# A layer of attention and experts on one core: the last batch's chain written out, and the experts' constants made at the start

## The chip, the cores and the metric

The kernel runs on one core of a Trainium2 chip. Times are microseconds of device time; the time before is 772.94 us, the median of three runs (772.51 to 775.43). A profile is one further execution, taken by the hardware profiler.

## The reference

The input x has 8 batches of 512 tokens with 256 channels, float32. The layer does

- x = x + attention(layernorm(x)): q, k, v from one product with `w_attn`, 16 heads of 16 channels, causal softmax, a product with `w_proj`
- x = x + moe(layernorm(x)): logits of 64 experts from `router_weight`, softmax, the 8 best of each token with their weights normed to 1. Each expert takes at most its first 128 tokens, in the order of the tokens over all 4096, and drops the rest. An expert computes `silu(t @ gate) * (t @ up)` and then `@ down`, with 96 inner channels, and its rows are added to the tokens' rows with the tokens' weights.

So an expert's list of tokens is known only when the last batch has been routed.

## The kernel before

`attention` runs over the batches, `experts` over the 64 experts. Each is a block with one instruction stream per engine, ordered by hand, with semaphores between them; all engines meet between the blocks.

In `attention` a batch goes through three passes of `body(i, rep)`, which has 8 pairs of heads (p) with 5 fills of a PSUM bank (f) each. In pass i the row maxima of the scores of batch i and its exponentials are made; at fixed places (p, f) stand jobs of other batches, in the tables `JOBS` (TensorE), `ACT_AT`, `DVE_AT` (VectorE) and `POOL_AT`. An entry (name, k, off) is the k-th part of a job for batch i + off. `walk` runs the passes: -1 to 2 written out, 3 to 6 as a loop, 7 to 10 written out again. In passes 9 and 10 nothing is left but jobs: pass 9 has the tail of batch 7, pass 10 its ranks.

The jobs of the tail, in their order:
- `o` turns the attention's sums, and VectorE divides them into `y` (L776, L778). `yT` turns y (TensorE L584, ScalarE L539). `proj` multiplies by `w_proj` (L625), and VectorE adds x, loaded into `xb`, to give `x2` (L786).
- `stat2`, `aggr2` (L755, L759), `rstd2` on GpSimd (L431, L433) and `shift2` (L762) prepare the norm; `norm2` writes `row` on ScalarE (L485). `x2T` turns it, `lg` makes the logits (L635), ScalarE copies them to SBUF (L510).
- `top8`, `cut`, `choose` mark the 8 best of each token (L792, L796, L803). `ex` takes exponentials on ScalarE, `w0` to `w3` norm the weights (from L809) and write them into `row`, which SP stores to `table_d` (L356).
- `ch` turns the marks into `chosenT` (L641, L547), one row per expert. `count` is a running sum over the 512 tokens (L828). Eight `find` instructions (L833) look in the counts for the ranks 1 to 64 in one half of the partitions and 65 to 128 in the other. `keep` (L838 to L844) turns the places found into token numbers, and keeps the smallest in `first`, [128, 64].

All of TensorE's jobs write into two PSUM banks, `ps_jobs`, by turns (`BANK`): before a job, TensorE waits until the job before it on that bank was taken out. Scores have five banks of their own, and the sums one.

SP issues loads and stores in its own order: in pass 8 the second twelve experts' weights, in pass 9 `xb` of batch 7, the table of batch 6 and x2 of batch 7.

`experts` starts with constants on GpSimd (L959 to L971): an identity, `pick` that brings both halves together, and `aside`. VectorE writes `first` into the two diagonal blocks of `spread` (L1006), and one product with `pick` gives a column of 128 tokens per expert (L1107). From it comes `src_idx` (L1009). GpSimd then issues eight gathers of table rows (L979) and, for each expert, one indirect add into `acc` (L989) and one further gather. Between them an expert's rows are turned (L1138), multiplied (L1150), passed through tanh (L1081), `gated` and `hT` (L1033, L1036), projected (L1159) and weighted into `ys` (L1049, L1052). An expert's rows that the one before it also has are joined into one row (`tokens` L1117, `match` L1022).

Of the kernel before, what the change touches and what calls it, by code (L numbers as in the profile page):

```python
# [26 lines left out]
P = 128  # L27
# [74 lines left out]
def attention(nc, x, w_attn, w_proj, w_router, parts_d, acc, table_d, first, load_expert):  # L102
# [3 lines left out]
    with ExitStack() as ctx:  # L106
# [20 lines left out]
        ident = sb("ident", [P, P])  # L127
# [3 lines left out]
        zeros = sb("zeros", [P, C])  # L131
# [42 lines left out]

        s_w = sem("weights_in")
        s_passed = sem("passed")
        s_zero = sem("zeros_ready")
# [58 lines left out]
        s_rk = sem("rank_steps")  # L236

# [76 lines left out]
        def _(sp):  # L314
            def body(i, rep):
# [64 lines left out]
                if isinstance(i, int) and i == 0:  # L380
                    sp.wait_ge(s_zero, 1)
                    for n in range(3):
                        sp.dma_start(acc[N + CAP * n:N + CAP * n + CAP, :], zeros[:, :]).then_inc(s_acc, 16)
# [13 lines left out]
            walk(sp, body)  # L397
            sp.wait_ge(s_acc, 48)
# [4 lines left out]
        def _(pool):  # L403
            pool.memset(zeros[:, :], 0.0).then_inc(s_zero, 1)
# [21 lines left out]
            pool.wait_ge(s_const, 8)  # L426

# [45 lines left out]
            walk(pool, body)  # L473

        @block.scalar
        def _(act):
# [72 lines left out]
            def body(i, rep):  # L549
                for p in range(PAIRS):  # L550
                    for f in range(FP):
# [16 lines left out]
                        for name, k, off in ACT_AT.get((p, f), ()):  # L568
                            if there(rep, off):
                                take(name, k, i + off, (rep + off) % 2)  # L570

            walk(act, body)

        @block.tensor
        def _(pe):
# [69 lines left out]
            def body(i, rep):  # L645

                last = {BANK[j[2], j[3]]: (j, i - 1) for j in JOBS if there(rep - 1, j[4])}
                for p in range(PAIRS):
                    for f in range(FP):
# [6 lines left out]
                        for j in JOBS:  # L656
                            _, _, name, k, off = j
                            if j[0:2] != (p, f) or not there(rep, off):
                                continue
                            bank = BANK[name, k]  # L660
# [56 lines left out]
            walk(pe, body)  # L717

        @block.vector
        def _(dve):  # L720
# [125 lines left out]

            def body(i, rep):
                for p in range(PAIRS):
                    for f in range(FP):
# [8 lines left out]
                        for name, k, off in DVE_AT.get((p, f), ()):  # L858
# [14 lines left out]
            walk(dve, body)  # L873


def experts(nc, acc, table_d, first, wts, s_w, load_expert, out):
# [3 lines left out]
    with ExitStack() as ctx:  # L880
# [7 lines left out]
        spread = sb("spread", [P, CAP])  # L888
        coarse = sb("coarse", [P, CAP], BF16)
        fine = sb("fine", [P, CAP], BF16)  # L890
        pick = sb("pick", [P, E])
        pickb = sb("pickb", [P, E], BF16)
        ident = sb("ident2", [P, P])
        aside = sb("aside", [P, 2])
# [20 lines left out]
        s_cst = sem("consts2_ready")  # L915
        s_cf = sem("const2_fill")
        s_spr = sem("spread_ready")
# [40 lines left out]
        def _(pool):  # L958
            pool.memset(ident[:, :], 0.0).then_inc(s_cf, 1)  # L959
            pool.memset(pick[:, :], 0.0).then_inc(s_cf, 1)  # L960
            pool.memset(spread[:, :], 0.0).then_inc(s_cf, 1)
            pool.wait_ge(s_cf, 3)
            pool.affine_select(out=ident[:, :], in_=ident[:, :], compare_op=ALU.not_equal, fill=1.0, base=0,
                               pattern=[[-1, P]], channel_multiplier=1).then_inc(s_cst, 1)
            for n in range(2):
                pool.wait_ge(s_cst, n + 1)
                half = pick[HALF * n:HALF * n + HALF, :]
                pool.affine_select(out=half, in_=half, compare_op=ALU.not_equal, fill=1.0, base=0,
                                   pattern=[[-1, E]], channel_multiplier=1).then_inc(s_cst, 1)
            pool.wait_ge(s_cst, 3)  # L970
            pool.iota(aside[:, :], pattern=[[CAP, 2]], base=N + CAP, channel_multiplier=1,  # L971
                      allow_small_or_imprecise_dtypes=True).then_inc(s_cst, 1)

# [28 lines left out]
        def _(dve):  # L1002
            dve.wait_ge(s_cst, 4)

            for n in range(2):
                dve.tensor_scalar(spread[HALF * n:HALF * n + HALF, HALF * n:HALF * n + HALF],  # L1006
# [217 lines left out]
```

## Time and profile before

| | us |
|---|---|
| median of three runs | 772.94 |
| profiled execution | 777.54 |
| its span, first to last instruction | 775.8 |
| PE busy | 611.3 (79%) |
| DVE (VectorE) busy | 534.1 (69%) |
| ACT (ScalarE) busy | 385.6 (50%) |
| POOL (GpSimd) busy | 350.0 (45%) |

The profiled execution took 4.6 us longer than the median, and 1.7 us longer than its own span. Busy shares are means over stages that differ: attention fills the first 500 us, the experts' stage the last 230. PE stands for TensorE's products, PEld for its loads of weights; a float32 product stands in the trace as two of each. PEclk is the granted share of TensorE's 2.4 GHz.

### The profile page before, as it was taken

The page shows a single profiled execution, that of the slowest core. Times are in us where ns is not written, and L with a number is a line of the kernel's source. Part 1 is how long each engine was busy: PE and PEld are TensorE (multiplying, and loading weights), DVE is VectorE, ACT ScalarE, POOL GpSimd, SP SyncE. Part 2 cuts the span into 40 slices and gives each one's busy share as a digit, 9 for nine tenths or more (in the row PEclk, how much of TensorE's full clock was granted, in tenths as well). Part 3 has the DMA queues.
Part 4 walks back from the last instruction along what each step waited for, and adds up shares of the span by engine and source line. Part 5 has one row for each costly group of instructions (what it writes and reads, how often), then busy time and mean ns, then how long its engine had stood idle before and what let it go on. Part 6 is the DMA issues. An engine that isn't in the chain of part 4 may idle for free. (4 is left out here: it accounts for less than half of the span.)

```text
span 775.8 us, 15353 instructions
## 1 busy us (share of the span) xinstructions
PE 611.3 (79%) x4062; PEld 367.3 (47%) x4062; DVE 534.1 (69%) x2184; ACT 385.6 (50%) x816; POOL 350.0 (45%) x538
## 2 busy tenths in 40 slices
PE   2588899899999997999999994852588777777840
PEld 1233444446545544545546452431477655666630
DVE  1477667678889987889989992477277565655530
ACT  2225675576775684676685773521133333333310
POOL 3504343252352351352352431200587888888870
PEclk9967999899999999899999997875599999999985
DMA  3445517228228138128136117530289888855547
GB/s 112 117 129 155 139 47 199 57 89 211 92 84 219 64 108 198 64 84 218 65 114 162 63 37 210 173 126 34 83 201 212 184 186 186 187 93 92 97 66 226
DMA packets 74813, 100.52 MB, mean 130 GB/s; under 512 B 8800, under 2 KB 69216, under 8 KB 71520
## 3 DMA queue, kind: packets, MB, share of 16 engines
q1 hardware_dynamic: 61488, 77.36, 35.1%
q0 software_dynamic: 12288, 18.88, 14.1%
q10 hardware_dynamic: 944, 3.21, 1.3%
q8 instruction: 37, 0.61, 0.3%
q14 instruction: 56, 0.46, 0.2%
HBM read 68.22 MB, written 35.00 MB: 133 GB/s over the span
## 5 line engine op out<-in xcount | busy, mean ns | idle before, releaser
L855 DVE CUSTOM_DVE_ANT_0 junk<-ps_max,causal 128x512 bf16<-128x512 f32 (+3 forms) x512 | 225.8, 484 | 42.6 <-PE ps_max L680 41.3
L449 POOL TENSOR_SCALAR_AFFINE_SELECT pT<-pT 128x256 f32<-128x256 f32 (+1 forms) x320 | 116.4, 372 | 236.2 <-ACT pT L567 233.7
L567 ACT ACTIVATE pT<-ps_exp 128x512 f32<-128x512 f32 x320 | 179.8, 593 | 81.7 <-PE ps_exp L696 80.8
L680 PE MATMUL ps_max<-Ks,Qs 96*128 96x512 bf16 (+3 forms) x512 | 128.5, 316 | 16.6 <-DMA Qs<-parts_d 8.2
L696 PE MATMUL ps_exp<-Qs,Ks 99*128 99x512 bf16 (+3 forms) x512 | 125.3, 308 | 8.3 <-DMA Qs<-npT 7.1
L989 POOL DMA_INDIRECT acc_d<-ys,dst_idx x64 | 101.5, 1586 | 26.3 <-issue 18.4
L711 PE MATMUL ps_pv<-pT,Va 128*32 128x512 f32 (+3 forms) x1024 | 98.4, 456 | 2.6 <-ACT oT L501 2.6
L680 PEld LDWEIGHTS ps_max<-Ks,Qs 96*128 96x128 bf16 x512 | 44.0, 100 | 117.1 <-DVE rowmax L855 50.3
L979 POOL DMA_INDIRECT xe<-table_d,src_idx x64 | 63.3, 989 | 21.0 <-issue 15.2
L1150 PE MATMUL ps_h<-xeT,expert_weights 128*96 128x128 f32 x512 | 71.1, 284 | 0.0
L1033 DVE SCALAR_TENSOR_TENSOR gated<-th,ps_h 96x128 f32<-96x128 f32 x64 | 18.1, 283 | 72.5 <-ACT th L1081 72.5
L696 PEld LDWEIGHTS ps_exp<-Qs,Ks 99*128 99x128 bf16 x512 | 44.3, 99 | 38.6 <-ACT pT L567 14.5
L598 PE MATMUL ps_job<-xnT,wqkv 128*128 128x512 f32 x128 | 61.5, 617 | 0.8 <-ACT xnT L515 0.8
L1138 PE MATMUL ps_x<-ident,xe 128*128 128x128 f32 x128 | 30.9, 325 | 38.8 <-DMA xe<-table_d,src_idx 38.8
L1150 PEld LDWEIGHTS ps_h<-xeT,expert_weights 128*96 128x96 f32 x512 | 60.6, 169 | 0.1
L465 POOL TENSOR_TENSOR part<-rest,part 128x512 bf16<-128x512 f32 x32 | 36.9, 1157 | 40.5 <-ACT part L522 38.9
L1074 ACT ACTIVATE xeT<-ps_x 128x256 f32<-128x256 f32 x64 | 24.5, 383 | 59.5 <-PE ps_x L1138 59.2
L1138 PEld LDWEIGHTS ps_x<-ident,xe 128*128 128x128 f32 x128 | 21.9, 204 | 57.0 <-DMA xe<-table_d,src_idx 55.4
L833 DVE FIND_INDEX8 found<-count 128x8 uint32<-128x576 f32 x64 | 47.7, 751 | 0.0
L1081 ACT ACTIVATE th<-ps_h 96x128 f32<-96x128 f32 x64 | 17.5, 274 | 53.4 <-PE ps_h L1150 53.4
L1088 ACT ACTIVATE joined<-ps_joint 128x256 f32<-128x256 f32 x63 | 24.2, 384 | 39.6 <-PE ps_joint L1127 39.6
L625 PE MATMUL ps_job<-wp,yT 128*128 128x256 f32 x128 | 34.4, 416 | 11.6 <-DVE x L786 11.6
(114 smaller groups left out, 976.0 us busy)
## 6 DMA issues: line engine op xcount, KB each, us to landing
parts_d<-part SPq DMA_DIRECT2D x96, 128.0 KB
Ks<-parts_d SPq DMA_DIRECT2D x16, 384.0 KB, 4.3
Qs<-parts_d SPq DMA_DIRECT2D x16, 384.0 KB, 5.3
expert_weights<-in_L_ffn_gate_proj_dram SPq DMA_DIRECT2D x64, 96.0 KB, 2.7
expert_weights<-in_L_ffn_up_proj_dram SPq DMA_DIRECT2D x64, 96.0 KB, 2.8
expert_weights<-in_L_ffn_down_proj_dram SPq DMA_DIRECT2D x64, 96.0 KB, 3.2
table_d<-row SPq DMA_DIRECT2D x8, 640.0 KB, 3.1
xa<-in_L_attn_x_dram SPq DMA_DIRECT2D x8, 512.0 KB, 6.7
```

Source lines behind the costliest of these rows:

```text
L449: pool.affine_select(out=diag, in_=diag, compare_op=ALU.is_ge, fill=0.0, base=0, pattern=[[0, blocks], [1, P]], channel_multiplier=-1)\
L567: act.activation(dst, src, ACT.Exp, scale=SCALE).then_inc(s_exp, 1)
L598: mm = pe.matmul(ps_job[:, :], wqkv[:, a, c:c + P], xnT[:, a, :], start=(a == 0), stop=(a == CC - 1))
L680: mm = pe.matmul(ps_max[n % MBANKS][:, at:at + w], Qs[par][0:KROWS, h, P * qb:P * qb + P], Ks[par][0:KROWS, h, 0:w], start=True, stop=True)
L696: mm = pe.matmul(ps_exp[n % 2][:, at:at + w], Ks[par][0:MROWS, h, P * kb:P * kb + P], Qs[par][0:MROWS, h, P * kb:T], start=True, stop=True)
L711: mm = pe.matmul(ps_pv[32 * j:32 * j + 32, P * kb:T], Va[par][:, kb, h, :], pT[:, h % (2 * GH), at:at + T - P * kb], start=(kb == 0), stop ...
L833: dve.max_index(found[:, 8 * k:8 * k + 8], ranks[:, 8 * k:8 * k + 8], count[:, :]).then_inc(s_rk, 1)
L855: dve.tensor_tensor_reduce(junk[:, o:o + w], ps_max[n % MBANKS][:, at:at + w], causal[:, T - w:T], 1.0, 0.0, ALU.add, ALU.max, rowmax[:, q ...
L979: pool.indirect_dma_start(out=xe[:, e % RING, :], out_offset=None, in_=table_d, in_offset=bass.IndirectOffsetOnAxis(ap=src_idx[:, e:e + 1] ...
L989: pool.indirect_dma_start(out=acc, out_offset=bass.IndirectOffsetOnAxis(ap=dst_idx[:, e:e + 1], axis=0), in_=ys[:, e % YRING, :], in_offse ...
L1138: mm = pe.transpose(ps_x[n][:, CAP * j:CAP * j + CAP], rows[:, j, :], ident[:, :])
L1150: mm = pe.matmul(ps_h[n][0:I, CAP * m:CAP * m + CAP], wts[:, at, 2 * I * m + I * j:2 * I * m + I * j + I], xeT[:, n, j, :], start=(j == 0) ...
```

## The change

- The last two passes are gone. Each engine has instead a written-out tail for batch 7. Its jobs use the banks of the scores too, which are free by then: y turned into `ps_max[0]` and `ps_max[1]`, the projections into `ps_exp`, the turned norm into `ps_max[2]` and `ps_max[0]`, the logits into `ps_max[1]` and `ps_exp[0]`.
- The chain runs by halves of 256 tokens: x2 and its statistics, logits, top 8 to choice, the turned marks and the running sum. Top 8, cut, choice and exponentials read the logits in PSUM.
- The running sum, the searches and `keep` of batch 6 stand between `aggr2` of batch 7 and its choice. Batch 6's turned marks are made in the tail, behind the first half of y.
- In pass 8 VectorE does `o 3` ahead of `choose`.
- The weights of batch 7 come ahead of its searches. `keep` of batch 7 writes `spread` itself, in two halves.
- The identity of `attention` is used by `experts` too. `pick` and `aside` are made at GpSimd's start. `spread` takes the place of `zeros`: it is cleared at the start and stored to the accumulators' spare rows.

The core of the diff:

```diff
-            for i in range(B - 1, B + 3):
+            for i in range(B - 1, B + 1):
                 body(i, i)
...
             walk(sp, body)
+            sp.wait_ge(s_x2, 2 * (B - 1))
+            sp.dma_start(xb[:, :, :], x_v[B - 1]).then_inc(s_xb, 16)
+            sp.wait_ge(s_top, 15 * (B - 1))
+            sp.dma_start(table_v[B - 2], row[:, :, :]).then_inc(s_rowst, 16)
+            sp.wait_ge(s_x2, 2 * B)
+            sp.dma_start(acc_v[B - 1], x2[:, :, :]).then_inc(s_x2st, 16)
+            sp.wait_ge(s_topk, 18)
+            sp.dma_start(table_v[B - 1], row[:, :, :]).then_inc(s_rowst, 16)
...
             walk(act, body)
+            b = B - 1
+            for k in range(2):
+                act.wait_ge(s_yT_mm, 2 * b + k + 1)
+                act.activation(yT[:, :, 2 * P * k:2 * P * k + 2 * P],
+                               ps_max[k][:, :].rearrange("p (a t) -> p a t", a=CC), ACT.Copy).then_inc(s_yT, 1)
+            take("ch", 0, b - 1, None)
+            for t in range(TT):
+                take("norm2", t, b, None)
...
+            exps(0)
+            act.wait_ge(s_rk, RANK_STEPS * (b - 1) + RANK_0 + 1)
+            for k in range(2):
+                act.wait_ge(s_ch_mm, B + k)
+                act.activation(chosenT[:, 2 * P * k:2 * P * k + 2 * P],
+                               ps_jobs[k][:, :].bitcast(BF16)[:, 2 * P * k:2 * P * k + 2 * P],
+                               ACT.Copy).then_inc(s_ch, 1)
+            exps(1)
...
             walk(pe, body)
+            b = B - 1
...
+            pe.wait_ge(s_exp, NF * B)
+            pe.wait_ge(s_max, MAXIMA * B)
+            transposed(0, y, s_y, s_yT_mm, ps_max[0])
+            pe.wait_ge(s_top, 15 * (b - 1) + 11)
+            for t in range(TT):
+                mm = pe.transpose(ps_jobs[0][:, :].bitcast(BF16)[:, P * t:P * t + P],
+                                  chosen[:, t, :, :].rearrange("p r e -> p (r e)"), identb[:, :])
+            mm.then_inc(s_ch_mm, 1)
+            transposed(1, y, s_y, s_yT_mm, ps_max[1])
+            for k in range(2):
+                pe.wait_ge(s_yT, 2 * b + k + 1)
+                for t in (2 * k, 2 * k + 1):
+                    for a in range(CC):
+                        mm = pe.matmul(ps_exp[k][:, C * (t % 2):C * (t % 2) + C], yT[:, a, P * t:P * t + P],
+                                       wp[:, a, :], start=(a == 0), stop=(a == CC - 1))
+                mm.then_inc(s_pr_mm, 1)
...
+            def last_rank():
...
+                    dve.tensor_tensor_scan(count[:, T // 2 * n:T // 2 * n + T // 2], chosenT[:, T // 2 * n:T // 2 * n + T // 2],
+                                           chosenT[:, T // 2 * n:T // 2 * n + T // 2],
+                                           count[:, T // 2 - 1:T // 2] if n else chosen_before[:, 0:1],
+                                           ALU.add, ALU.max).then_inc(s_scan, 1)
+                weights()
+                dve.wait_ge(s_scan, 2)
+                for k in range(FINDS):
+                    dve.max_index(found[:, 8 * k:8 * k + 8], ranks[:, 8 * k:8 * k + 8], count[:, :]).then_inc(s_rk, 1)
...
+                for n in range(2):
+                    rows = slice(HALF * n, HALF * n + HALF)
+                    dve.scalar_tensor_tensor(out=spread[rows, rows], in0=first[rows, :], scalar=float(N - 2 * T),
+                                             in1=moved[rows, :], op0=ALU.add, op1=ALU.min).then_inc(s_spread, 1)
...
+                x2_half(0)
+                x2_half(1)
+                norm_step("aggr2", 0, b)
+                rank("count", 0, b - 1)
+                norm_step("shift2", 0, b)
+                for k in range(FINDS):
+                    rank("find", k, b - 1)
+                rank("keep", 0, b - 1)
+                for k in range(2):
+                    log = ps_logits[k][:, 0:2 * E].rearrange("p (t e) -> p t e", e=E)
+                    at = slice(2 * k, 2 * k + 2)
+                    dve.wait_ge(s_lg_mm, B + k)
+                    for t in range(2):
+                        dve.max(top[:, 2 * k + t, :], log[:, t, :]).then_inc(s_topk, 1)
...
+                    for r in range(2):
+                        dve.tensor_tensor(chosen[:, at, r, :], log, cut[:, at, :], ALU.not_equal).then_inc(s_topk, 1)
+                last_rank()
...
-                        for name, k, off in DVE_AT.get((p, f), ()):
+                        jobs = DVE_AT.get((p, f), ())
+                        if isinstance(i, int) and i == B and (p, f) == (7, 1):
+                            jobs = (jobs[0], jobs[2], jobs[1])
+                        for name, k, off in jobs:
...
         @block.vector
         def _(dve):
-            dve.wait_ge(s_cst, 4)
-
-            for n in range(2):
-                dve.tensor_scalar(spread[HALF * n:HALF * n + HALF, HALF * n:HALF * n + HALF],
-                                  first[HALF * n:HALF * n + HALF, :], float(N - T), None, ALU.add).then_inc(s_spr, 1)
             dve.wait_ge(s_idx_mm, 1)
```

## Rows read from the trace of the kernel before

**Rows 1.** Busy by stretch: bounds, length, PE, PEld, DVE, ACT, POOL, PEclk, DMA, GB/s.

```profile
506.00:507.00 1.00, 0.59 (x4) 0.35 (x4) 0.97 (x5) 0.09 (x1) 0.00 (x0) 0.57 0.67 199
512.00:513.00 1.00, 1.00 (x3) 0.46 (x2) 0.00 (x0) 0.00 (x0) 0.00 (x0) 0.52 0.21 68
...
560.00:561.00 1.00, 1.00 (x7) 1.00 (x7) 0.00 (x0) 0.00 (x0) 0.06 (x1) 0.63 0.71 213
...
580.00:640.00 60.00, 47.03 (x320) 38.57 (x318) 38.51 (x144) 20.34 (x61) 48.53 (x38) 1.00 0.90 193
```

**Rows 2.** Timeline, GpSimd, first gather and add: start, us, engine, line, operation [idle before <-releaser].

```profile
546.92 1.30 POOL L979 DMA_INDIRECT xe<-table_d,src_idx  x1 [1.82 <-DVE src_idx L1009]
...
560.94 1.62 POOL L989 DMA_INDIRECT acc_d<-ys,dst_idx  x1 [3.95 <-DVE ys L1049]
```

**Rows 3.** Timeline from 512 to 560 us, shift2 to the last first_token.

```profile
520.29 0.16 DVE L762 SCALAR_TENSOR_TENSOR shift<-mv,rstd 128x4 f32<-128x4 f32 x1 [1.55 <-POOL rstd L433]
...
524.69 3.65 PE L635 MATMUL ps_job<-wr,xn2T 128*128 128x64 f32 x16 [0.84 <-ACT xn2T L543]
...
528.85 0.61 DVE L792 MAX8 top<-logit 128x8 f32<-128x64 f32 x4 [4.75 <-ACT logit L510]
...
530.54 0.76 DVE L803 TENSOR_TENSOR chosen<-logit,cut 128x256 bf16<-128x256 f32 x2
...
531.96 0.40 DVE L809 TENSOR_TENSOR wts<-ex,chosen 128x256 f32<-128x256 f32 x1
...
534.85 1.28 DVE L828 TENSOR_TENSOR_SCAN count<-chosenT,chosen_before 128x512 f32<-128x512 bf16 x1
...
542.74 0.22 DVE L844 SCALAR_TENSOR_TENSOR first_token<-first_token,moved 128x64 f32<-128x64 f32 x1
```

**Rows 4.** Timeline from 500 to 518 us, the last o to the statistics.

```profile
504.00 0.66 PE L616 MATMUL ps_job<-ident,oT 128*128 128x128 f32 x4 [0.60 <-DVE y L778]
...
506.23 0.59 PE L641 MATMUL ps_job<-identb,chosen 128*128 128x128 bf16 x4 [1.57 <-DVE chosen L803]
506.29 0.42 DVE L778 TENSOR_TENSOR y<-ps_job,rsum 128x256 f32<-128x256 f32 x1
506.62 0.43 SPq L351 DMA_DIRECT2D xb<-in_L_attn_x_dram  x1
...
509.51 3.67 PE L625 MATMUL ps_job<-wp,yT 128*128 128x256 f32 x8
509.99 0.23 DVE L844 SCALAR_TENSOR_TENSOR first_token<-first_token,moved 128x64 f32<-128x64 f32 x1
513.32 0.69 DVE L786 TENSOR_TENSOR x<-ps_job,xb 128x512 f32<-128x512 f32 x1 [3.10 <-PE ps_job L625]
...
514.06 1.99 PE L625 MATMUL ps_job<-wp,yT 128*128 128x256 f32 x8 [0.88 <-DVE x L786]
...
516.92 1.41 DVE L755 BATCH_NORM_STATS2 stats<-x 128x6 f32<-128x256 f32 x4
```

**Rows 5.** Timeline from 462 to 466 us: half of y turned, batch 6.

```profile
464.37 0.66 PE L584 MATMUL ps_job<-ident,y 128*128 128x128 f32 x4 [0.73 <-ACT chosenT L547]
```

**Rows 6.** The tile xb from 470 to 530 us, its two loads.

```profile
DMA to landing us min/median/max: 3.4/3.8/4.1
```

**Rows 7.** Timeline from 512 to 560 us, the experts' constants.

```profile
543.26 0.20 POOL L959 MEMSET ident<- 128x128 f32 x1 [23.01 <-POOLq L106]
...
545.13 0.41 DVE L1006 TENSOR_SCALAR spread<-first_token 64x64 f32<-64x64 f32 x2 [2.17 <-POOL aside L971]
```

**Rows 8.** Timeline from 0 to 16 us, GpSimd's first norm.

```profile
9.39 0.24 POOL L431 TENSOR_SCALAR ve<-mv 128x4 f32<-128x4 f32 x1 [3.51 <-DVE mv L759]
```

**Rows 9.** The page's DMA issues: out<-in, queue, count, KB, median us to landing.

```profile
xb<-in_L_attn_x_dram SPq DMA_DIRECT2D x8, 512.0 KB, 7.7
```

**Rows 10.** The chain that ended last, two experts in a row: start, us, what.

```profile
555.60 0.40 PE ps_idx L1117 x2
...
559.08 0.40 PE ps_idx L1117 x2
```

More of the change, by code:

```diff
@@ L126, in attention @@
         wr = sb("wr", [P, CC, E])
-        ident = sb("ident", [P, P])
+        first = sb("first_token", [P, HALF])
         identb = sb("identb", [P, P], BF16)
@@ L717, in _, with transposed @@
             walk(pe, body)
+            b = B - 1
+            def transposed(k, src, ready, done, bank):
+                pe.wait_ge(ready, TT * b + 2 * k + 2)
+                turned(bank, src, k).then_inc(done, 1)
+            pe.wait_ge(s_exp, NF * B)
[14 more added lines that the diff above has]
+                mm.then_inc(s_pr_mm, 1)
+            for k in range(2):
+                transposed(k, row, s_row, s_x2T_mm, ps_x2T[k])
+            for k in range(2):
+                pe.wait_ge(s_x2T, 2 * b + k + 1)
+                for t in (2 * k, 2 * k + 1):
+                    for a in range(CC):
+                        mm = pe.matmul(ps_logits[k][:, E * (t % 2):E * (t % 2) + E], xn2T[:, a, P * t:P * t + P],
+                                       wr[:, a, :], start=(a == 0), stop=(a == CC - 1))
+                mm.then_inc(s_lg_mm, 1)
+            pe.wait_ge(s_ch, b)
+            for k in range(2):
+                pe.wait_ge(s_topk, 7 * k + 7)
+                for t in (2 * k, 2 * k + 1):
+                    mm = pe.transpose(ps_jobs[k][:, :].bitcast(BF16)[:, P * t:P * t + P],
+                                      chosen[:, t, :, :].rearrange("p r e -> p (r e)"), identb[:, :])
+                mm.then_inc(s_ch_mm, 1)
         @block.vector
@@ L873, in _, with experts @@
             walk(dve, body)
-def experts(nc, acc, table_d, first, wts, s_w, load_expert, out):
+            tail()
+def experts(nc, acc, table_d, ident, spread, pick, aside, wts, s_w, load_expert, out):
     RING = 12
@@ L1184, in layer_kernel @@
     with ExitStack() as ctx:
-        first = ctx.enter_context(nc.sbuf_tensor("first_token", [P, HALF], F32))
+        ident = ctx.enter_context(nc.sbuf_tensor("ident", [P, P], F32))
+        spread = ctx.enter_context(nc.sbuf_tensor("spread", [P, CAP], F32))
+        pick = ctx.enter_context(nc.sbuf_tensor("pick", [P, E], F32))
+        aside = ctx.enter_context(nc.sbuf_tensor("aside", [P, 2], F32))
         s_w = [ctx.enter_context(nc.semaphore(f"expert_weights_in{k}")) for k in range(WRING)]
@@ L1193, in load_expert @@
             sp.dma_start(wts[0:I, k, 4 * I:WROW], down[e]).then_inc(s_w[k], 16)
-        attention(nc, x, w_attn, w_proj, w_router, parts_d, acc, table_d, first, load_expert)
-        experts(nc, acc, table_d, first, wts, s_w, load_expert, out)
+        attention(nc, x, w_attn, w_proj, w_router, parts_d, acc, table_d, ident, spread, pick, aside, load_expert)
+        experts(nc, acc, table_d, ident, spread, pick, aside, wts, s_w, load_expert, out)
 _INS = ["L0_attn_x", "L0_attn_w_attn", "L0_attn_w_proj", "L0_ffn_router_weight", "L0_ffn_gate_proj",
```

106 lines of the change are left out of this document (79 added, 27 removed).

## The prediction

> **What bounds the kernel now.** I read first the stretch view, because the last batch's chain has nothing beside it and an average over the run says nothing of it. In the experts' stage GpSimd is the busy engine: between 580 and 640 us it is busy 48.53 of 60 us with 38 instructions, 19 pairs of one gather and one add, 3.16 us a pair [rows 1]. The timeline shows that its first add starts at 560.94 after 3.95 us of idle time that the first weighted rows (`ys`) ended, and that the first gather started at 546.92 [rows 2]. From there the stage is a queue of 64 pairs: whatever moves the first gather moves the end by as much, as long as the 14.02 us between the two and the pairs stay what they are. So the question is when `src_idx` is ready.
>
> Before it stands a chain without cover, from about 504 us: y of batch 7, its turning, projection, norm, logits, choice, ranks, then the experts' constants. I cut it in three: A, up to the start of `shift2` at 520.29; B, from there to the end of the last `first_token` at 542.74 + 0.22 = 542.96, 22.67 us; C, from there to the first gather, 3.96 us [rows 2, 3].
>
> **A, up to shift2.** The reader sees in the timeline that TensorE ends the last o at 504.00 + 0.66 = 504.66 and then stands for 1.57 us until VectorE has `chosen` of batch 6, at 506.23; only behind that batch's `chosenT` does it turn y, because both use one bank [rows 4]. After the change:
> - y's first half is turned at 504.66, in that pause (0.66 at full clock [rows 5]). It costs nothing; the pause covers it, and without it 0.66 would be added.
> - VectorE does `o 3` ahead of `choose`. The two fill the same time, whose end is the last y's, 506.29 + 0.42 = 506.71 [rows 4]; now `chosen` ends there. Its transposes start some 0.15 later (as before: 506.23 after an end near 506.08), 506.86, and take 0.59 [rows 4]: 507.45. The second half of y follows them in TensorE's order: 0.66, 508.11. This is a wait added: behind it in TensorE's queue stand both projections, and the chain waits for those. Its price is in these times.
> - The projections no longer wait for a bank that VectorE must empty (0.88 us before the second half [rows 4]). At full clock a half takes 1.99 [rows 4]: 510.1 and 512.1. The first add needs xb, issued at 506.62 with 3.4 to 4.1 us to landing [rows 4, 6], 510.0 to 510.7, and VectorE, which ends its old work at 509.99 + 0.23 [rows 4]: so it runs by 510.7, and with its two of the four statistics (0.69 + 0.04 + 0.71 [rows 4]) ends by 512.15. The second add starts at 512.25 and with its statistics ends at 513.69.
> - From the end of the statistics (516.92 + 1.41 = 518.33) to `shift2` the trace has 1.96 us, GpSimd's power among them [rows 3, 4]. The scan of batch 6 (1.28 [rows 3]) is put into that time; without cover it would cost 1.28. So `shift2` starts at 515.65: 4.64 us earlier.
>
> All this holds for TensorE at 2.4 GHz. Before, the granted clock fell to 1.2 GHz within the microsecond at 506, after the pauses, and came back near 513 [rows 1]; the first projection took 3.67 there [rows 4]. With that again y's second half takes 1.3 and the first projection ends at 512.45, the second at 514.45, `shift2` starts at 518.0: 2.3 us gained. If the second is slow too, 0.6. I take full clock: the pause of 1.57 us is now broken by 0.66 us of work, and what follows runs without stops.
>
> The Trainium skill, "TensorE: Matmul & The Clock Gate", Part 1 (The HAM clock gate), says that a throttled array is the default and that activity is what releases it, and that the point at which it does differs from run to run. By that rule full clock is likelier than before, yet not safe, and executions of one kernel may differ by the 2.3 us between the two cases.
>
> **B, shift2 to the ranks.** Counted from `shift2`:
> - Eight searches and the closing operations take 542.96 - 536.13 (end of the scan) = 6.83 [rows 3]. Batch 6's come first, from 0.1 to 6.93. Before, only part of them lay in this idle time; the last, with the closing, came behind the logits.
> - The norms, turnings and logits run under them. Both halves' logits were in PSUM at 524.69 + 3.65 = 528.34, shift + 8.05 [rows 3]; the first half, with half of the 3.65, near 6.2. The search thus covers the first half and outlasts it by 0.7: here VectorE becomes the bound. The copy of logits (528.34 to 528.85, 0.51) is gone.
> - Top 8, cut, maximum and choice took from 528.85 to 530.54 + 0.76 = 531.30, 2.45 for four tiles [rows 3]. A half is 1.23 and, with a second set of waits, 1.45 (1.23 to 1.9 are the ends: all shared, or nothing but the columns saved). Two halves: 6.93 to 9.83. `chosen` now comes 1.2 us earlier than before (11.01), and the closing of batch 6, which ran until 534.85, stands ahead of it.
> - The scan by halves: 0.69 each (half of 1.28 and an overhead). The first ends at 10.5, the second waits for its transposes and copy (half of 0.59, half of 0.60 and the hand-overs, 0.95 in all) and ends at 11.5.
> - The weights now stand ahead of the searches: four instructions, the dearest 0.40 [rows 3], at most 1.6: 13.1. The store of the table, issued there, has all the searches as cover.
> - Eight searches, then one copy and one addition less, and two halves for one write: 6.7. End 19.8.
> - Twelve operations now read logits from PSUM. A product of 256 columns takes 0.42 from PSUM and 0.40 from SBUF [rows 3, 4]: 0.02 each, 0.25 together. End 20.05; gain 22.67 - 20.05 = 2.6. The ends are 0 (halves that save nothing) and 3.6.
>
> The Trainium skill, "VectorE: DVE Perf Modes", section on the TRN2 errata, gives an operation from PSUM a fixed part of 120 cycles against 58 from SBUF at 0.96 GHz. By that estimate the twelve would cost 0.78 us and not 0.25, and the forecast would be half a microsecond later; the two rows bear out only a third of it.
>
> **C, to the first gather.** GpSimd began its constants 0.30 after the last rank and the halves of `spread` followed them, ending at 545.13 + 0.41 = 545.54; the gather came 1.38 later [rows 2, 7]. Constants and halves leave: 0.30 + 1.38 = 1.68 remain of 3.96, gain 2.3. The constants now stand at GpSimd's start, where it idles 3.51 us before its first norm at 9.39 [rows 8]. The same instructions took from 543.26 to about 545.1, 1.9, without the identity less: covered, and if that idle time were gone at most 1.9 would return. The zero stores now repeat a 128-column tile: three transfers early in the run, which nothing waits for until the end; 0, and at worst a fraction of a microsecond in batch 0.
>
> **Sum.** 4.6 + 2.6 + 2.3 = 9.5 us, against the profiled execution's 777.54 (span 775.8 and 1.7 around it), so 768.0 there. That execution is 4.6 above the median of the runs, 772.94; the gain is taken off the median: 763.4.
>
> **Rivals.**
> 1. The clock falls again in the gap. For: it did, and the pause before `chosen` stays. Against: that pause is now shorter by the turned half. 2.3 + 2.6 + 2.3 = 7.2: 765.7.
> 2. xb binds. The load stands behind the second lot of expert weights in the queue. Its median over all batches is 7.7 us [rows 9]: landing at 514.3, `shift2` at 514.3 + 2 x 1.44 + 1.96 = 519.15, gain 1.1 in A, 6.0 in all: 766.9. Against: this very load landed within 4.1.
> 3. The halves and the early searches do not do what they say: VectorE, in order, has the same work, and B gives nothing. 6.9: 766.0.
> 4. The end does not move, the first add waiting for something other than `ys`: 772.9. Against: its idle time names `ys`.
> 5. The other side: TensorE stays at 1.2 GHz in the experts' stage. There one expert took 559.08 - 555.60 = 3.48 us [rows 10], 0.32 more than a pair on GpSimd; the stage would be bound by TensorE. Over 64 experts that is 20 us, less the gain: 784. It decides from 30 such experts on (9.5 / 0.32). Against: the clock came back near 560.7 [rows 1], and a bound TensorE is a busy one.
>
> **How the numbers follow.** Forecast 0.48, rivals in order 0.30, 0.07, 0.08, 0.04, 0.03. The forecast alone spans 761.5 to 765, by the ends of B and C. From 760.5, for the ends of B and a phase of the clock that helps in the first expert, to 768.5, which takes in rivals 1 to 3. A change of 0.5% is 3.9 us, about what a measurement of this kernel can tell from none: the first four cases are faster by more, but for a few hundredths at their ends: 0.89; within it 0.08; slower 0.03.
>
> **What would show it.** In the changed trace: y's first turning before batch 6's `chosen`; projections of 2 us a half without idle time between (or 3.7, rival 1); the adds waiting for projections and not xb; `shift2` about 4.6 us earlier; eight searches right behind it and no idle VectorE until the second `chosen`; some 20 us to the end of `spread`; the gather 1.7 us behind that; 14 us to the first add. I am wrong where one of these is off by a microsecond or more, or where the pairs behind the first add take other than 3.16.

## The result, and the profile after

The changed kernel takes 766.59 us, the median of 14 runs (763.81 to 769.69), against 773.8 for the kernel before in 14 runs beside it (768.8 to 777.57). The ratio is 0.9893, with a 95% interval of 0.987 to 0.9916: faster by 7.2 us by the medians, by some 8 by the ratio. The forecast was 763.4 and a gain of 9.5; the range, 760.5 to 768.5, holds the time.

The profiled execution of the changed kernel has a span of 767.9 us (before 775.8). I measure the tail from K, the end of VectorE's last `first_token` of batch 5, the last old work ahead of the tail: 510.22 before, 509.18 after. That difference of 1.04 us arises ahead of the last o, from whose end to K it is 5.56 us in both, and counts as difference between executions (in the runs below K lies between 504.63 and 511.21, but for weights_late, which changes what stands ahead of K and has 491.80).

| from | to | before | after | gain | forecast |
|---|---|---|---|---|---|
| K | `shift2` | 10.07 | 7.85 | 2.22 | 4.64 |
| `shift2` | end of the ranks (after: of `spread`) | 22.67 | 19.64 | 3.03 | 2.6 |
| there | first gather | 3.96 | 1.57 | 2.39 | 2.3 |

Together 7.64 of 9.5. The first part missed; the other two came as worked out, within half a microsecond.

The timeline of the kernel after, first part (start, us, engine, line, operation, [idle before <-releaser]; it answers [rows 4]):

```profile
503.46 0.60 PE L639 MATMUL ps_max<-ident,y 128*128 128x128 f32 x4
...
504.10 1.65 SPq L1349 DMA_DIRECT2D expert_weights<-in_L_ffn_down_proj_dram  x1
...
505.73 0.40 PE L786 MATMUL ps_job<-identb,chosen 128*128 128x128 bf16 x4 [1.67 <-DVE chosen L898]
...
506.40 3.62 PE L794 MATMUL ps_exp<-wp,yT 128*128 128x256 f32 x16
...
507.21 0.43 SPq L406 DMA_DIRECT2D xb<-in_L_attn_x_dram  x1
...
508.95 0.23 DVE L939 SCALAR_TENSOR_TENSOR first_token<-first_token,moved 128x64 f32<-128x64 f32 x1
511.40 0.69 DVE L993 TENSOR_TENSOR x<-ps_exp,xb 128x512 f32<-128x512 f32 x1 [2.22 <-DMA xb<-in_L_attn_x_dram]
...
514.29 0.38 DVE L854 BATCH_NORM_AGGREGATE mv<-stats 128x2 f32<-128x6 f32 x4
514.59 1.25 DVE L923 TENSOR_TENSOR_SCAN count<-chosenT,chosen_before 128x512 f32<-128x512 bf16 x1
514.76 1.10 POOL L456 TENSOR_SCALAR ve<-mv 128x4 f32<-128x4 f32 x1 [20.21 <-DVE mv L854]
515.95 1.05 POOL L458 TENSOR_TENSOR rstd<-ve,minus_half 128x4 f32<-128x4 f32 x1
517.03 0.16 DVE L857 SCALAR_TENSOR_TENSOR shift<-mv,rstd 128x4 f32<-128x4 f32 x1 [1.19 <-POOL rstd L458]
```

The reader is to see three things. The first half of y is turned ahead of the marks, and both projections run in one piece of 3.62 us, at full clock. They end at 510.02, but the first add starts only at 511.40, after 2.22 us of idle time that ends with xb. And `ve` of GpSimd takes 1.10 us beside the running sum of VectorE, and ends 0.02 us after it; its median over the 16 in the trace is 0.23.

The rest of the chain, same view (it answers [rows 2, 3]):

```profile
520.32 1.88 PE L803 MATMUL ps_max<-wr,xn2T 128*128 128x64 f32 x8
...
522.27 0.75 DVE L928 FIND_INDEX8 found<-count 128x8 uint32<-128x576 f32 x1
...
523.81 0.36 DVE L1012 MAX8 top<-ps_max 128x8 f32<-128x64 f32 x2
...
527.59 0.75 DVE L963 TENSOR_TENSOR_SCAN count<-chosenT,count 128x256 f32<-128x256 bf16 x1 [0.25 <-ACT chosenT L624]
528.26 0.40 DVE L946 TENSOR_TENSOR wts<-ex,chosen 128x256 f32<-128x256 f32 x1
...
536.20 0.47 DVE L981 SCALAR_TENSOR_TENSOR spread<-first_token,moved 64x64 f32<-64x64 f32 x2
...
538.24 1.30 POOL L1139 DMA_INDIRECT xe<-table_d,src_idx  x1 [21.25 <-DVE src_idx L1164]
...
552.21 1.62 POOL L1149 DMA_INDIRECT acc_d<-ys,dst_idx  x1 [3.90 <-DVE ys L1204]
```

The logits of the first half are in PSUM at 522.20, while VectorE still searches for batch 6 and goes on without a wait: VectorE is the bound here, as forecast. From the gather to the first add it is 13.97 (before 14.02). The first add came 8.73 us earlier and the last one 8.16 (747.50 against 755.66), as the 64 adds took 195.29 us from first to last against 194.72; over all the runs this is 194.68 to 196.26.

### The profile page after: what moved, and what is told of

Read it like the earlier page. It is cut to its first block and busy times, and to the rows that moved or that the text cites. A ratio compares the mean times of both kernels' runs of the same rounds, so it can differ in the third digit from the quotient of the medians.

```text
span 767.9 us, 15338 instructions
## 1 busy us (share of the span) xinstructions
PE 608.3 (79%) x4062; PEld 366.0 (48%) x4062; DVE 534.7 (70%) x2186; ACT 384.0 (50%) x816; POOL 350.3 (46%) x535
## 5 line engine op out<-in xcount | busy, mean ns | idle before, releaser
L865 DVE TENSOR_TENSOR rest<-ps_job,part 128x512 f32<-128x512 f32 x32 | 22.1, 691 | 29.3 <-ACT part L545 25.2
L1033 DVE DVE_READ_ACCUMULATOR2_ANT rowmax<- 128x1 f32 x512 | 41.8, 82 | 0.0
```

What stands on the lines that cost most here:

```text
L1033: dve.tensor_tensor_reduce(junk[:, o:o + w], ps_max[n % MBANKS][:, at:at + w], causal[:, T - w:T], 1.0, 0.0, ALU.add, ALU.max, rowmax[:, q ...
```

## The experiments

Each compares its own trace by distances from K or from `shift2`, since whole times of single executions differ by several microseconds. "xb_early" and the like are the names of the runs.

**xb_early: the late load.** SP issues xb of batch 7 ahead of the second lot of weights.

```diff
+                    sp.wait_ge(s_x2, 2 * (B - 1))
+                    sp.dma_start(xb[:, :, :], x_v[B - 1]).then_inc(s_xb, 16)
                     sp.wait_ge(s_sT, NF * (B - 1))
                     for e in range(WRING // 2, WRING):
                         load_expert(sp, e)
...
             walk(sp, body)
-            sp.wait_ge(s_x2, 2 * (B - 1))
-            sp.dma_start(xb[:, :, :], x_v[B - 1]).then_inc(s_xb, 16)
```

> One edit to the changed kernel: SP issues the load of the last xb ahead of the second twelve experts' weights, not behind them. Theory (the load was late and bound the chain: issued at 507.21, landed near 511.35, VectorE waited 2.22 us): VectorE adds x as soon as it has ended its old work, shift2 starts near 11.3 us after the end of the last o (13.4 in the changed kernel, 15.6 before), the rest is the same, and the run is about 2.1 us shorter than the changed kernel, near 764.5 if the kernel before shows 773.8. Rival (the wait only covers something as late, TensorE's projections or VectorE's own queue): shift2 stays at 13 us or more and the time within half a microsecond of the changed kernel. In both, GpSimd's addition of eps beside VectorE's scan still takes about 1.1 us.

```profile
508.11 0.69 DVE L993 TENSOR_TENSOR x<-ps_exp,xb 128x512 f32<-128x512 f32 x1
...
513.74 0.16 DVE L857 SCALAR_TENSOR_TENSOR shift<-mv,rstd 128x4 f32<-128x4 f32 x1 [1.19 <-POOL rstd L458]
```

The first add starts at 508.11, as VectorE's old work ends (K, 508.15), without a wait; `shift2` starts at 513.74, K + 5.59 against K + 7.85: 2.26 us, the whole wait. Time 766.27 us, ratio 0.9885 (0.9832 to 0.9938): two microseconds can't be told from the changed kernel by the runs' times, but they can in the trace.

**scan_early: the running sum beside GpSimd.** Batch 6's running sum goes ahead of the adds, into the wait for xb.

```diff
+                rank("count", 0, b - 1)
                 x2_half(0)
                 x2_half(1)
                 norm_step("aggr2", 0, b)
-                rank("count", 0, b - 1)
                 norm_step("shift2", 0, b)
```

> One edit to the changed kernel: VectorE's running sum of batch 6 stands ahead of the last batch's x2, in the wait for xb, and no longer beside GpSimd's two instructions. Theory (the scan holds GpSimd up: its addition of eps ended 0.02 us after the scan did): the addition takes 0.23 us again and not 1.10, and from the first aggr2 to shift2 it is 1.93 us and not 2.74; shift2 comes 0.8 earlier against the x2. Rival (GpSimd is slow there for another reason, its first work after 20 us of idle time): it stays at 1.1 and 2.74. The load of xb is left where it was, so this is also a second look at how late it is issued and lands: if the late issue is this kernel's own, VectorE waits again by 1 us or more.

Its timeline:

```profile
504.67 1.28 DVE L923 TENSOR_TENSOR_SCAN count<-chosenT,chosen_before 128x512 f32<-128x512 bf16 x1
506.92 0.69 DVE L993 TENSOR_TENSOR x<-ps_exp,xb 128x512 f32<-128x512 f32 x1 [0.97 <-DMA xb<-in_L_attn_x_dram]
...
510.28 0.23 POOL L456 TENSOR_SCALAR ve<-mv 128x4 f32<-128x4 f32 x1 [20.28 <-DVE mv L854]
```

`ve` is back at 0.23, and from the first `aggr2` to `shift2` it is 1.86 instead of 2.74. `shift2` starts at K + 7.04, 0.81 earlier. So the sum does hold GpSimd's instruction; why, the next three runs tell.

**xb_early_scan_later.** With xb early, VectorE waits for `ve` before the running sum (one line, `dve.wait_ge(s_ve2, B)`, ahead of it).

> The run with xb early, and VectorE waits for GpSimd's addition of eps before it begins the running sum, which then runs beside GpSimd's power alone. Theory (the scan holds up what GpSimd reads or writes while it runs, and the addition is nearly all that, the power mostly arithmetic): the addition takes 0.23 us, the power stays near 1.05 and at most waits for the scan's end; from the first aggr2 to shift2 2.1 to 2.4 us, not 2.74. Rival (any GpSimd instruction beside the scan stands still until it ends): the power takes 2.2 us or more and shift2 comes 3.2 us or more after the first aggr2.

```profile
513.38 0.23 POOL L456 TENSOR_SCALAR ve<-mv 128x4 f32<-128x4 f32 x1 [17.95 <-DVE mv L854]
513.69 2.08 POOL L458 TENSOR_TENSOR rstd<-ve,minus_half 128x4 f32<-128x4 f32 x1
```

Now `ve` is free and the power behind it takes 2.08 instead of 1.05: it starts 0.05 after the sum (513.64) and ends 0.85 after the sum's end. From `aggr2` to `shift2` it is 2.89, worse than 2.74. Neither range was met: both figures lie well above the theory's (1.05, and 2.1 to 2.4) and somewhat under the rival's (2.2 and 3.2 or more). The rival is the nearer one: whichever instruction meets the sum is held by it, though of the power's 1.05 about 0.2 had passed when the sum ended.

**xb_early_find_early.** With xb early, one of the eight searches of batch 6 stands between the running sum and `shift2`, beside the power.

> Two edits to the changed kernel: xb is loaded ahead of the second twelve experts' weights, and the first of batch 6's eight searches stands between the running sum and shift2, where VectorE waited 1.2 us for GpSimd. Theory (VectorE's work bounds the way from aggr2 to spread, so work put into that wait shortens it by its length): against the run with xb early alone, shift2 stays at 5.6 us after VectorE's old work, and the end of spread moves from 24.7 to 24.0 after it; against the changed kernel 3.0 us in all, the run near 0.985 of the kernel before. Rival (the search beside GpSimd's power holds that up as the scan does): shift2 comes 0.3 to 0.7 later and the gain of 0.7 is gone.

```profile
510.95 1.05 POOL L458 TENSOR_TENSOR rstd<-ve,minus_half 128x4 f32<-128x4 f32 x1
510.96 0.75 DVE L928 FIND_INDEX8 found<-count 128x8 uint32<-128x576 f32 x1
512.03 0.16 DVE L857 SCALAR_TENSOR_TENSOR shift<-mv,rstd 128x4 f32<-128x4 f32 x1 [0.32 <-POOL rstd L458]
```

A search that starts 0.01 after the power doesn't lengthen it (1.05); what a search that starts first would do, this run does not show. The wait ahead of `shift2` falls from 1.19 to 0.32, and from `shift2` to the end of `spread` it is 18.91 instead of 19.64. In this execution the granted clock had fallen (below), so its distance from K says nothing. Time 764.13, ratio 0.9871 (0.9838 to 0.9904).

**scan_mixed: what holds GpSimd.** A search runs over one input, `count`; the running sum has two, and both are `chosenT` in SBUF. With xb early, the sum reads one of its two inputs from the PSUM bank of the turned marks.

```diff
-                rank("count", 0, b - 1)
+                turned_marks = ps_jobs[0][:, :].bitcast(BF16)[:, 0:T]
...
+                dve.tensor_tensor_scan(count[:, 0:T], chosenT[:, :], turned_marks, chosen_before[:, 0:1],
+                                       ALU.add, ALU.max).then_inc(s_rk, 1)
```

> xb of batch 7 is loaded ahead of the second lot of weights, as in the run xb_early, and the running sum of batch 6 reads one of its two inputs from the PSUM bank that holds the turned marks, instead of both from SBUF. Theory (the two engines share a port, taken by a VectorE operation with two SBUF inputs): with one SBUF input GpSimd is not held; `ve` takes 0.23 us beside the sum, the power 1.05, first aggr2 to shift2 1.93 instead of 2.74, and shift2 starts at K + 4.8 (xb_early: K + 5.59; K is the end of batch 5's last first_token). Rival (a running sum holds GpSimd whatever it reads): `ve` 1.10, 2.74, K + 5.6. Second rival: the sum itself becomes longer from PSUM (over 1.55 us) and shift2 waits for VectorE: between 1.93 and 2.7. The time: about 0.8 us under xb_early by the theory, ratio near 0.988; the runs can tell it from the kernel before, not from the changed kernel.

```profile
511.02 1.25 DVE L1005 TENSOR_TENSOR_SCAN count<-chosenT,chosen_before,ps_job 128x512 f32<-128x512 bf16 x1
511.19 0.23 POOL L456 TENSOR_SCALAR ve<-mv 128x4 f32<-128x4 f32 x1 [19.03 <-DVE mv L854]
511.50 1.05 POOL L458 TENSOR_TENSOR rstd<-ve,minus_half 128x4 f32<-128x4 f32 x1
512.58 0.16 DVE L857 SCALAR_TENSOR_TENSOR shift<-mv,rstd 128x4 f32<-128x4 f32 x1 [0.31 <-POOL rstd L458]
```

The same sum, as long as before and at the same place, no longer holds GpSimd: 0.23, 1.05, and 1.86 from `aggr2` to `shift2`. So what holds GpSimd is the two inputs in SBUF, not the sum as such. `shift2` stands at K + 5.78 and not at K + 4.8, since the projections took 4.47 at a fallen clock (0.50 from 503 to 506) and the adds waited 0.94 for them; the last run below, at full clock, has K + 4.71. Time 764.94, ratio 0.9872 (0.984 to 0.9904).

The Trainium skill, "SBUF — State Buffer", section "SBUF: two separate sides", has this as a rule: VectorE and GpSimd share a pair of ports under an exclusive lock, and a VectorE operation with two SBUF inputs that starts first holds off a GpSimd operation that reads SBUF until it ends. The traces agree on who is held (1.10 and 2.08 beside the sum from SBUF, 0.23 and 1.05 beside the sum from PSUM), though the power was not held for the whole of the sum. The rule spoke against a part of this change, and the prediction did not weigh it.

**pause_open: rival 1.** The first half of y is turned behind batch 6's marks (the call `transposed(0, y, ...)` moves below `mm.then_inc(s_ch_mm, 1)`).

> One edit to the changed kernel: the first half of y is turned behind batch 6's marks, so TensorE's pause before them is left open, 2.1 us with nothing in it. Theory (turning y in the pause keeps the clock up): the granted clock falls to 1.2 GHz near the pause as it did before the change, a half of the projection takes near 3.7 us and not 1.8, and the second x2 waits for TensorE and comes 1.1 to 2.7 us later. Rival (the clock would have stayed up anyway): both halves take 1.8 to 2.0 us, they end near 511.5, and the second x2 still waits for nothing but VectorE.

Its stretches (columns as in [rows 1]):

```profile
506.00:507.00 1.00, 0.00 (x0) 0.00 (x0) 0.97 (x4) 0.90 (x4) 0.00 (x0) 0.81 0.76 215
507.00:508.00 1.00, 0.15 (x2) 0.18 (x3) 1.00 (x5) 0.00 (x0) 0.00 (x0) 0.50 0.70 195
...
510.00:513.00 3.00, 3.00 (x8) 2.44 (x8) 1.15 (x6) 1.09 (x2) 0.00 (x0) 0.50 0.85 304
```

With the pause left open (2.19 us without TensorE) the clock falls to 1.2 GHz and both projections take 5.42 together. The second add starts 0.7 later from K than in the changed kernel. I had expected 1.1 to 2.7; but the changed kernel's own adds were already late for xb, and that hides the rest. This is one execution. The kernel before and consts_alone, which leave the pause open too, also ran the first projection at the lower clock (3.67 and 3.46 for one half). Of the eleven executions traced here that fill the pause, the changed kernel's included, nine ran both projections in 3.62, and two, xb_early_find_early and scan_mixed, in 4.58 and 4.47 with the clock at 0.50 for some 3 us. So the fall is rarer with the turned half in the pause, but it still comes.

**search_late: batch 6's searches in idle time.** The eight searches and `keep` of batch 6 go behind the choice of batch 7, ahead of `last_rank`.

> One edit to the changed kernel: batch 6's eight searches and keep stand behind the last batch's choice, not ahead of it. Theory (from shift2 to the ranks VectorE is the bound, and the part's gain is the idle time it fills while norms and logits run): VectorE idles some 5 us until the first logits, and the end of spread moves from 19.6 to near 24.6 us after shift2. Rival (the searches only stand in the logits' way, since they outlast them by 1.6 us): the choice comes 1.6 us earlier and the end of spread moves by less than 2 us.

```profile
518.31 0.36 DVE L1009 MAX8 top<-ps_max 128x8 f32<-128x64 f32 x2 [5.05 <-PE ps_max L803]
```

VectorE stands idle for 5.05 us before the first top 8, and from `shift2` to the end of `spread` it is 25.06 instead of 19.64. The place of the searches is worth 5.4 us, more than the whole gain of that part.

**whole_choice: the halves.** Top 8 to choice, marks, exponentials and running sum of batch 7 over all four tiles at once, the weights ahead of the sum; the rest as changed.

```diff
-                for k in range(2):
-                    log = ps_logits[k][:, 0:2 * E].rearrange("p (t e) -> p t e", e=E)
...
+                log = ps_logits[0][:, 0:TT * E].rearrange("p (t e) -> p t e", e=E)
+                dve.wait_ge(s_lg_mm, B + 1)
+                for t in range(TT):
+                    dve.max(top[:, t, :], log[:, t, :]).then_inc(s_topk, 1)
```

> The changed kernel with the last batch's choice, exponentials, turned marks and running sum of all 512 tokens at once, the weights ahead of the sum; x2 and its statistics stay in halves. Theory (VectorE's work is the bound, and halves only fill the time in which marks are turned and exponentials made): the end of spread moves from 19.6 to about 20.1 us after shift2, 19.9 to 20.6. Rival (the halves carry a real overlap of logits, choice and sum): 21 us or more. Second rival (the doubled fixed costs of the halves eat it): 19.6 or less.

From `shift2` to the end of `spread` it is 20.18: the halves are worth 0.54 us. Two of its lines give a price for logits in PSUM:

```profile
520.20 0.62 DVE L997 MAX8 top<-ps_max 128x8 f32<-128x64 f32 x4
...
521.86 0.76 DVE L1006 TENSOR_TENSOR chosen<-ps_max,cut 128x256 bf16<-128x256 f32 x2
```

Against 0.61 and 0.76 from SBUF [rows 3]: reading PSUM cost 0.01 and 0.00 here, over six operations.

**consts_alone: the constants.** The kernel before, with only the experts' constants and the cleared `spread` made at GpSimd's start and the identity shared.

> The kernel before with one part of the change alone: identity, pick, aside and the cleared spread are made at GpSimd's start and kept, and nothing is made between the blocks; the last two passes and VectorE's two writes into spread stay. Theory: from the end of the last first_token to the first gather 0.30 + 0.41 + 1.38 = 2.1 us, not 3.96, and the first norm on GpSimd starts at 9.4 us as before, so 1.9 us of gain. Rival (the time between the blocks is the engines' meeting, or the constants come back at the start): 3 us or more, or the first norm later by over half a microsecond.

From the last `first_token` (540.14) to the gather (542.21) it is 2.07 us instead of 3.96: 1.89 gained, without a cost at the start, where GpSimd still idles 2.42 us before its first norm at 9.23 (after 2.55, before 3.51 [rows 8]). The other half microsecond of this part is left for writing `spread` in `keep`, which no run has alone.

**code_120 and code_200: the long issue.** In the changed kernel xb is issued 3.59 us after the last o ends (before 1.96 [rows 4]), 1.63 us later. Of this 1.22 is one issue of weights that takes 1.65 instead of 0.43; the rest is that the lot of 36 began 0.45 later against the last o (in pause_open and consts_alone, where no long issue stands late in the lot, xb is issued 2.30 and 2.22 after the last o). The trace's view of the DMA queues has a second entry beside the data queue in just that stretch, from 504 to 506:

```profile
q1 hardware_dynamic: 367, 0.26, 46.4%
q8 instruction: 1, 0.02, 3.5%
```

In the kernel before this load comes between 512 and 514, with xb landed; in pause_open between 508 and 510, in the time in which xb took 5.6 to land. Over all fourteen traces 22 loads of q8, 16 KB each, fall into a lot of weights, and beside each stands an issue of 1.05 to 2.13 us. A second queue of instructions, q14, brings loads of 8 KB; those some 3 us into the first lot stand beside issues of 0.79 at most. To see whose instructions these are, I put 120 and 200 waits, all long satisfied, into TensorE's stream, in its idle time at 472.

```diff
+                            if name == "proj" and k == 1 and isinstance(i, int) and i == B:
+                                for _ in range(120):
+                                    pe.wait_ge(s_exp, 1)
```

> The changed kernel with 120 more waits in TensorE's stream, all satisfied long before, put where it stands idle for 11.5 us (from 471.8, ahead of batch 6's second projection); nothing else. K is the end of batch 5's last first_token. Theory: the one SP issue of 1.2 to 1.8 us near K - 5 stands beside a load of 16 KB of instructions (queue q8), and that queue carries TensorE's instructions, so the load comes at a fixed count of them. With 120 more, the load and the long issue come 8 to 15 us earlier, between K - 19 and K - 10, and no issue between K - 6 and the issue of xb exceeds 0.5 us; xb is issued about as late as before, since the long issue still lies in the same row of 36. Rival: the loads belong to another engine, or to time and traffic: load and long issue stay within 1.5 us of K - 5. TensorE's idle time covers the waits (at most 60 ns each, 7 us).

> The same with 200 waits. Theory: the load comes before or at the very start of the second lot of weights (K - 26 to K - 18), the lot is issued without a long issue but for the one that stood at its start already, xb is issued 2.0 to 2.6 us after the last o ends (3.59 in the changed kernel, 1.96 before the change), and the first add of the residual waits 0.6 to 1.2 instead of 2.22. Rival: load and long issue stay near K - 5 and the wait is 2.2 again.

The long issue starts at K - 5.08 in the changed kernel, at K - 6.46 with 120 and at K - 11.21 with 200, each time beside its load (in the microsecond from 502, and from 495). With 120 that is within the rival's bound, and hardly farther than without added waits: in the eight other runs of the changed order without added waits that have it, it stands at K - 4.44 to K - 6.25. With 200 it lies 5 us outside. That speaks for TensorE's instructions, but it is one execution, and the load ahead of it went the other way, from K - 36.8 in the changed kernel to K - 34.3 with 120 and K - 33.5 with 200, which a fixed count of instructions does not give. In xb_early_find_early and scan_mixed that same load came 11 and 12 us later, with no edit to TensorE. So whose instructions these are, and what sets the load's place, is not settled; both forecasts missed. The issue stayed within the 36 in both: xb was issued 3.22 after the last o, and the add waited 1.43 and 1.55. The Trainium skill, "Runtime: NRT & Kernel Launch", section "Instruction fetch mechanics", says that an engine's instructions come by a DMA queue of its own in blocks of 16 KiB, and calls the cost mostly hidden. The size agrees for q8 (37 packets, 0.61 MB in the profile's page), not for q14 (56 packets, 0.46 MB); and the 1.22 us were not hidden, as VectorE waited for the load behind them.

**weights_late: the same fault one batch earlier.** Looking for other loads behind a lot of weights, I found that from 472 to 482 VectorE does nothing and TensorE next to nothing, before and after alike: xb of batch 6 and the transposed maxima of batch 7 stand behind the first lot. In this run the first lot comes behind both and behind xb of batch 7, the second behind batch 6's table; the rest as scan_mixed.

```diff
-                if isinstance(i, int) and i == B - 1:
...
                     sp.wait_ge(s_x2, 2 * (B - 1))
                     sp.dma_start(xb[:, :, :], x_v[B - 1]).then_inc(s_xb, 16)
+                    sp.wait_ge(s_v_mm, 2 * B)
+                    sp.wait_ge(s_pst, PST * B)
+                    for e in range(WRING // 2):
+                        load_expert(sp, e)
...
             sp.dma_start(table_v[B - 2], row[:, :, :]).then_inc(s_rowst, 16)
+            sp.wait_ge(s_sT, NF * (B - 1))
+            for e in range(WRING // 2, WRING):
+                load_expert(sp, e)
```

> The run scan_mixed, with SP's order changed once more: in the changed kernel as in the one before, the load of xb of batch 6 and the transposed maxima of batch 7 (into Qs) stand behind the first twelve experts' weights, 36 issues, and from 472 to 482 us no engine works (VectorE's add waits 14.3 us for xb, TensorE 11.5 for that add). Here the first lot comes behind both and behind xb of batch 7, and the second lot behind the table store of batch 6. Theory: this wait is on the path that sets the end. xb lands before VectorE's other work ends, TensorE waits only for the transposed maxima (issued near 469.5, some 2 us, landed 2 to 3 later), so 7 to 10 us go, and up to 2 more as its clock does not fall there (the projection of batch 6 took 3.78 at half clock): the last add moves by 8 to 12 us, 754 to 758 us, ratio 0.973 to 0.980. Rival 1: the idle time is only handed on, as attention of batch 7 waits for something else after 483 (the loads of Ks and Qs); then under 2 us, ratio 0.984 to 0.988. Rival 2: the weights, now issued until some 510 us, hold up the table store or the first gathers, and part of the gain is lost.

The waits of the changed kernel between 468 and 484 (us in total, times, longest), then that stretch in it and in weights_late:

```profile
DVE x L881 <- DMA xb<-in_L_attn_x_dram: 14.3, 1, 14.3
...
PE ps_job L680 <- DVE x L881: 11.5, 1, 11.5
```

```profile
472.00:482.00 10.00, 0.00 (x0) 0.00 (x0) 0.00 (x0) 0.93 (x2) 0.60 (x2) 0.59 0.63 184
```

```profile
472.00:482.00 10.00, 8.05 (x80) 3.35 (x72) 4.48 (x17) 8.35 (x16) 4.04 (x10) 1.00 0.91 263
```

The median is 750.74 us (748.52 to 755.01), under the 754 to 758 that I expected; the ratio is 0.9724 (0.9693 to 0.9755), clear of the changed kernel's interval. From batch 4's last `first_token` to K it is 27.91 us instead of 41.69: 13.8 of the stretch are gone, somewhat more than the 8 to 12 expected, with the clock at 1.00 throughout. Neither rival shows: between 464 and 480 no engine's wait is longer than 2.7 us, and batch 7's table was stored at 509.98, 7.7 us ahead of the first gather (517.72). This kernel beats both.

## Why the prediction was right in part

- **What bounds the kernel: right.** The last add moves with the first gather to within 0.5 us, and the pairs between 580 and 640 us take 3.19 us before, after and in every run; the 3.16 of the prediction is 60 us over 19 pairs, which the window does not hold exactly. Rivals 4 and 5 did not occur.
- **A, up to shift2: the mis-sized term.** Forecast K + 5.43, measured K + 7.85. The miss of 2.42 has two parts, each shown by a run. The first add starts at K + 2.22 and not at K + 0.48: 1.74, of which 1.63 is the later issue of xb and 0.1 the landing. The step that failed is "issued at 506.62", a time taken over from the trace of before without asking what else in SP's row would move (xb_early). And from the statistics' end to `shift2` it is 2.77 and not 1.96: 0.81, for the running sum that I had put at nothing under the cover of GpSimd's work, although it holds that work (scan_early, scan_mixed). The adds and statistics between took 0.13 less than in the sum. Without the wait and the stop `shift2` would start at K + 4.8, earlier than forecast; weights_late, where both are gone, has K + 4.71.
- **Rival 1, the clock.** It did not occur in the profiled execution. It occurred in two of the eleven executions that fill the pause, at a smaller price than forecast: some 1 us in scan_mixed, not 2.3. So the full clock of the profiled execution was likely, not certain. "Likelier than before, yet not safe" holds.
- **Rival 2, xb.** Its mechanism is what happened, at 1.7 instead of 3.6 us. I had put it at 0.07, on the strength of one landing in 4.1; the landing was 4.2 and harmless, the issue was what came late.
- **B: right.** 19.64 against 20.05. The searches carry it; the halves, from which I expected part, give 0.54. The PSUM price of 0.25 did not appear in the two groups of whole_choice. Still less did the estimate of 0.78, which came from the Trainium skill, "VectorE: DVE Perf Modes", section on the TRN2 errata.
- **C: right.** 1.57 against 1.68, and the cover at the start held.
- **The time.** The forecast was 3.2 us too low. 2.3 of it is gain that did not come (9.5 against 7.2 by the medians; the trace has 7.64), and 0.9 is the base: 772.94 was the median of three runs, 773.8 is that of fourteen. That the range held in spite of A is owed to its width, made for rivals 1 to 3, and to half a microsecond more from B and C than forecast. By the prediction's own signs two of its steps were wrong: the adds waited for xb and not for the projections, and `shift2` came 2.22 earlier and not 4.6.

## What to carry to other kernels

An edit that brings an instruction earlier shortens the path only as far as the next load: follow SP's row from the issue, not from the landing, and look for bulk loads ahead of a load that something waits for. Work put under another engine's cover must not take what that engine needs; between VectorE and GpSimd ask how many inputs of the VectorE instruction lie in SBUF. And read first the stretches in which the busiest engines do nothing: 10 us lay open there, ahead of a tail that was being shortened by 8.

## What the hardware showed that I had not expected

- VectorE's running sum with both inputs in SBUF holds a GpSimd instruction beside it (`ve` 1.10 for 0.23, the power 2.08 for 1.05). With one input in PSUM (0.23 and 1.05) nothing is held.
- Beside each of the 22 loads of 16 KB of instructions one of SP's issues takes 1.05 to 2.13 us instead of 0.43. The place of the load moves with edits that touch no DMA (K + 2.4 in the kernel before, K + 12.3 in consts_alone, K - 2.2 in pause_open, K - 4.9 in the changed kernel); what sets it is open.
- TensorE's clock fell in two of eleven executions with the same order of work in the pause, and in all three that left the pause open.
